# Routing weights applied to each expert's down sums, with router and experts in one block

**Profile.** One profiled execution on the slowest core, in us unless ns is written; L12 is line 12 of the kernel. 1 busy time (PEld: TensorE's weight loads), 2 busy tenths in 40 slices (PEclk: granted clock), 3 DMA queues, 4 the chain that ended last, 5 costly groups with the idle time before them and its releaser, 6 DMA issues. The chain is left out here.

```text
span 711.4 us, 13311 instructions
## 1 busy us (share of the span) xinstructions
PE 602.2 (85%) x3580; PEld 492.3 (69%) x3580; DVE 587.9 (83%) x1282; ACT 454.6 (64%) x1094; POOL 227.9 (32%) x435
## 2 busy tenths in 40 slices
PE   2979889988999999899999336899997689797996
PEld 2757778767887778778787325666666577575885
DVE  4768899878898788998889747899983599979995
ACT  3657777766777677767777125888883356344563
POOL 1553334323333333333335354722132321414000
PEclk9989999999999999999999868999998699998999
DMA  8020000000000000000000002000000220200000
GB/s 255 17 54 2 2 29 3 1 1 0 0 30 0 1 0 0 0 0 1 1 1 1 1 4 82 1 1 0 0 0 1 78 77 2 77 1 0 0 0 29
DMA packets 15342, 13.48 MB, mean 19 GB/s; under 512 B 1984, under 2 KB 14656, under 8 KB 15296
## 3 DMA queue, kind: packets, MB, share of 16 engines
q1 hardware_dynamic: 15072, 12.94, 6.2%
q10 hardware_dynamic: 224, 0.03, 0.0%
HBM read 12.44 MB, written 0.52 MB: 18 GB/s over the span
## 5 line engine op out<-in xcount | busy, mean ns | idle before, releaser
L516 ACT ACTIVATE p_raw<-bank,bias 128x512 f32<-128x512 f32 x128 | 87.7, 688 | 43.1 <-DVE bias L587 39.4
L582 DVE TENSOR_REDUCE neg_max<-bank 128x1 f32<-128x512 f32 x128 | 86.9, 679 | 5.9 <-issue 4.0
L657 POOL TENSOR_SCALAR p_norm<-p_raw,rinv 128x512 f32<-128x512 f32 x128 | 87.0, 692 | 0.1
L606 DVE TENSOR_TENSOR pT_lo<-bank,pT_hi 128x512 fp32r<-128x512 f32 x128 | 82.4, 685 | 3.9 <-issue 2.3
L534 ACT ACTIVATE pT_hi<-bank 128x512 fp32r<-128x512 f32 x128 | 69.7, 599 | 24.9 <-PE bank L439 23.4
L1472 ACT ACTIVATE act_hi<-act_f 128x512 fp32r<-128x512 f32 x56 | 35.4, 632 | 58.9 <-DVE act_f L1515 58.8
L439 PE MATMUL bank<-ident,p_norm 128*128 128x128 f32 x512 | 66.8, 273 | 0.4 <-DVE pT_lo L606 0.4
L439 PEld LDWEIGHTS bank<-ident,p_norm 128*128 128x128 f32 x512 | 59.8, 141 | 9.3 <-issue 1.2
L451 PE MATMUL bank<-pT_hi,vals 128*128 128x256 f32 x256 | 64.9, 286 | 1.5 <-DVE o_lo L598 1.5
L451 PE MATMUL bank<-pT_lo,vals 128*128 128x256 f32 x256 | 64.0, 283 | 0.0
L426 PE MATMUL bank<-keys,q_hi 128*128 128x512 f32 x128 | 54.7, 427 | 3.0 <-ACT p_raw L516 2.8
(11 more groups left out here) (272 smaller groups left out, 1731.3 us busy)
## 6 DMA issues: line engine op xcount, KB each, us to landing
ctx_raw<-in_ctx SPq DMA_DIRECT2D x4, 512.0 KB, 4.7
wkv_raw<-in_L_xattn_Wkv SPq DMA_DIRECT2D x2, 1024.0 KB, 11.1
gu_raw<-in_L_ffn_w_gate SPq DMA_DIRECT2D x4, 448.0 KB, 3.6
gu_raw<-in_L_ffn_w_up SPq DMA_DIRECT2D x4, 448.0 KB, 4.3
dn_raw<-in_L_ffn_w_down SPq DMA_DIRECT2D x4, 448.0 KB, 5.1
wout_raw<-in_L_xattn_Wout SPq DMA_DIRECT2D x2, 512.0 KB, 14.8
x<-in_x SPq DMA_DIRECT2D x1, 512.0 KB, 6.8
wq_raw<-in_L_xattn_Wq SPq DMA_DIRECT2D x1, 512.0 KB, 10.2
```

Source lines behind the costliest of these rows:

```text
L516: act.activation(p_raw[:, h % 2, t, :], s_bank[t][:, :], ACT.Exp, bias=bias[:, h % H, t:t + 1], scale=X_SCALE, accum_out=row_sum[:, h % H, ...
L582: dve.tensor_reduce(neg_max[:, h % H, t:t + 1], s_bank[t][:, :], AX_X, ALU.max, negate=True).then_inc(max_s, 1)
L606: dve.tensor_tensor(pT_lo[:, h % 2, 2 * half:2 * half + 2, :], t_bank[half][:, :].rearrange("p (j n) -> p j n", j=2), f(pT_hi[:, h % 2, 2 ...
L657: pool.tensor_scalar(p_norm[:, h % 2, t, :], p_raw[:, h % 2, t, :], rinv[:, h % H, t:t + 1], 1.0, ALU.mult, ALU.mult).then_inc(p_norm_s, 1)
```

**Starting point.**

| | before |
|---|---|
| time, median of 3 runs | 719.25 us (715.19 to 719.41) |
| span of the profiled execution | 711.4 us |
| TensorE matmul busy | 602.2 us, 85% of the span |
| VectorE (DVE) busy | 587.9 us, 83% |
| ScalarE (ACT) busy | 454.6 us, 64% |
| GpSimd (POOL) busy | 227.9 us, 32% |

**Task.**

```python
x = x + ao @ wo
h = _rmsnorm(x, ln2_w)
probs = softmax(h @ router_w)                       # 8 experts
topv, topi = top_k(probs, 2)
topv = topv / sum(topv)
weights = sum(one_hot(topi, 8) * topv[..., None])   # (tokens, 8)
gate = einsum('bsd,edm->bsem', h, w_gate)           # m = 448
up   = einsum('bsd,edm->bsem', h, w_up)
act  = silu(gate) * up * weights[..., None]
moe  = einsum('bsem,emd->bsd', act, w_down)
return x + moe
```

**Modification.**

`route` and `experts` become one function with one block. `up` is no longer weighed: VectorE multiplies `silu(gate)` directly with the up bank. Each expert's down matmuls of one token half go to a bank of their own, so that the shared slab's down matmul becomes two of 64 rows, one for each expert's bank. VectorE multiplies the finished bank (16 in all) by the routing weights, and GpSimd adds it to a sum in SBUF; at the end the sum is transposed, and the residuals (added on GpSimd) are added to it. The routing weights are transposed once to `wT`, written to DRAM and read back broadcast to all partitions. The gate and up matmuls of the first four slabs are issued before the routing weights are waited for. Four slabs of `act_hi` and `act_lo` are kept instead of two. The loops are unrolled. Gate and up had three banks each, and have three now. The top-2 chain on VectorE (`routing_weights`) is the one of before.

```diff
-def residual(pe, k, c, x, first):
...
-def route(nc, k, dram):
...
-def experts(nc, k, dram, out):
+def route_and_experts(nc, k, dram, out):
...
-        wide_mix = sb("wide_mix", [P, 2, TOK])
-        up_w = sb("up_w", [P, 2, BANK])
+        KEPT, LATE = 4, 4
+        wT = sb("wT", [E, TOK])
+        act_hi, act_lo = sb("act_hi", [P, KEPT, BANK], F32R), sb("act_lo", [P, KEPT, BANK], F32R)
+        y_w, acc = sb("y_w", [P, 2, BANK]), sb("acc", [P, CH, BANK])
+        y_bank = [bank(f"y_bank{i}") for i in range(2)]
...
+        U, UNITS_ALL = CH * SLABS, PAIRS * CH * SLABS
+        YS = PAIRS * CH * 2
+            return n // U, n % U // SLABS, n % SLABS
+
+        def last_slab(i):
+
+            return i // 2 * SLABS + (MIXED, SLABS - 1)[i % 2]
+
+        def sum_done(n):
+
+            place = n % SLABS
+            return 2 * (n // SLABS) + (place == SLABS - 1) if n >= 0 and place in (MIXED, SLABS - 1) else None
...
+            sp.wait_ge(k.split_s, 1)
+            fetch_pair(sp, k, dram, 1)
+            sp.wait_ge(wT_s, CH)
+            sp.dma_start(rows, wT[:, :]).then_inc(rows_out, 16)
+            sp.wait_ge(rows_out, 16)
+            for g in range(PAIRS):
+                for e in (2 * g, 2 * g + 1):
+                    sp.dma_start(wide[:, e, :], rows[e, :].partition_broadcast(P)).then_inc(wide_in[g], 16)
+                if g + 2 < PAIRS:
+                    sp.wait_ge(k.split_s, g + 2)
+                    fetch_pair(sp, k, dram, g + 2)
...
+            def gate_up(n):
+                g, c, s = where(n)
+                if n % U == 0:
+                    pe.wait_ge(k.split_s, g + 1)
+                if n < U and n % SLABS == 0:
+                    pe.wait_ge(lo_s, c + 1)
+                if n < 3:
+                    pe.wait_ge(h2T_s, CH)
+                else:
+                    pe.wait_ge(silu_s, n - 2)
+                    pe.wait_ge(mul_s, n - 2)
+                for which, out in ((0, g_bank[n % 3]), (1, u_bank[n % 3])):
+                    for m, (w, x) in enumerate(((k.gu_hi, h2T_hi), (k.gu_hi, h2T_lo), (k.gu_lo, h2T_hi))):
+                        last = pe.matmul(out[:, :], w[:, g % 2, which, s * P:(s + 1) * P],
+                                         x[:, c * BANK:(c + 1) * BANK], start=m == 0, stop=m == 2)
+                last.then_inc(gu_ps, 1)
+
+            def down(n):
+                g, c, s = where(n)
+                pe.wait_ge(a_lo_s, n + 1)
+                first, second = 2 * (n // SLABS), 2 * (n // SLABS) + 1
+                if s == 0 and first >= 2:
+                    pe.wait_ge(y_out_s, first - 1)
+                if s == MIXED and second >= 2:
+                    pe.wait_ge(y_out_s, second - 1)
+                if n < SLABS and s in (0, MIXED):
+                    pe.wait_ge(wT_s, CH)
+                for m, (w, x) in enumerate(((k.dn_hi, act_hi), (k.dn_hi, act_lo), (k.dn_lo, act_hi))):
+                    if s == MIXED:
+                        pe.matmul(y_bank[0][:, :], w[0:SPLIT, g % 2, s, :], x[0:SPLIT, n % KEPT, :], start=False, stop=m == 2)
+                        last = pe.matmul(y_bank[1][:, :], w[SPLIT:P, g % 2, s, :], x[SPLIT:P, n % KEPT, :], start=m == 0, stop=False)
+                    else:
+                        last = pe.matmul(y_bank[s > MIXED][:, :], w[:, g % 2, s, :], x[:, n % KEPT, :], start=s == 0 and m == 0,
+                                         stop=s == SLABS - 1 and m == 2)
+                last.then_inc(down_ps, 1)
+
+            def weights_first():
+
+                pe.wait_ge(weights_s, 1)
+                for t in range(TT):
+                    last = pe.transpose(w_bank[t // 4][0:E, (t % 4) * P:(t % 4 + 1) * P], weights[:, t, :], k.ident[:, :])
+                    if t % 4 == 3:
+                        last.then_inc(wT_ps, 1)
+
+            def tokens_first(c):
+
+                pe.wait_ge(added_s, YS - (CH - 1 - c) * 2)
+                pe.wait_ge(silu_s, UNITS_ALL)
+                pe.wait_ge(mul_s, UNITS_ALL)
+                for t in range(4):
+                    last = pe.transpose(out_bank[c][:, t * P:(t + 1) * P], acc[:, c, t * P:(t + 1) * P],
+                                        k.ident[:, :])
+                last.then_inc(out_ps, 1)
+
+            for n in range(UNITS_ALL + 2):
+                if n < UNITS_ALL:
+                    gate_up(n)
+                if n == LATE:
+                    weights_first()
+                    for held in range(LATE - 2):
+                        down(held)
+                if n >= LATE:
+                    down(n - 2)
+            for c in range(CH):
+                tokens_first(c)
...
+                act.activation(h2T_hi[:, i * BANK:(i + 1) * BANK], h2T_bank[i][:, :], ACT.Copy).then_inc(hi_s, 1)
+            for i in range(2):
+                act.wait_ge(lo_s, i + 1)
+                act.activation(h2T[:, i * BANK:(i + 1) * BANK], h2T_bank[i][:, :], ACT.Copy).then_inc(h2T_s, 1)
...
+            def head(n):
+                act.wait_ge(mul_s, n + 1)
+                if n >= KEPT:
+                    act.wait_ge(down_ps, n - KEPT + 1)
+                act.activation(act_hi[:, n % KEPT, :], act_f[:, n % 2, :], ACT.Copy).then_inc(a_hi_s, 1)
+
+            for n in range(UNITS_ALL + 1):
+                if n >= 1:
+                    head(n - 1)
+                if n < UNITS_ALL:
+                    silu(n)
+                if n == LATE - 1:
+                    weights_first()
...
+            pool.tensor_tensor(x_sum[:, :, :], k.x1[:, :, :], x2[:, :, :], ALU.add).then_inc(x_sum_s, 1)
+
+            def add(i):
+
+                c = i // 2 % CH
+                pool.wait_ge(y_out_s, i + 1)
+                if i // 2 < CH and i % 2 == 0:
+                    pool.tensor_scalar(acc[:, c, :], y_w[:, i % 2, :], 1.0, 1.0, ALU.mult, ALU.mult).then_inc(added_s, 1)
+                else:
+                    pool.wait_ge(added_s, i)
+                    pool.tensor_tensor(acc[:, c, :], acc[:, c, :], y_w[:, i % 2, :], ALU.add).then_inc(added_s, 1)
+
+            for i in range(YS):
+                add(i)
+                if i % 4 == 3 and i // 4 + 2 < PAIRS:
+                    g = i // 4 + 2
+                    split_pair(pool, k, g, g % 2, (down_ps, (g - 1) * U))
...
-                def weigh(n):
...
-                    last = dve.tensor_tensor(up_w[:, n % 2, :], u_bank[n % 3][:, :], w, ALU.mult)
...
+                dve.tensor_tensor(h2T_lo[:, cols], h2T_bank[i][:, :], f(h2T_hi[:, cols]), ALU.subtract).then_inc(lo_s, 1)
...
+            def product(n):
+                g, c, s = where(n)
+                dve.wait_ge(gu_ps, n + 1)
+                if n >= 2:
+                    dve.wait_ge(a_lo_s, n - 1)
+                dve.wait_ge(silu_s, n + 1)
+                dve.tensor_tensor(act_f[:, n % 2, :], u_bank[n % 3][:, :], gate[:, n % 2, :], ALU.mult).then_inc(mul_s, 1)
+
+            def tail(n):
+                dve.wait_ge(a_hi_s, n + 1)
+                dve.tensor_tensor(act_lo[:, n % KEPT, :], act_f[:, n % 2, :], f(act_hi[:, n % KEPT, :]), ALU.subtract).then_inc(a_lo_s, 1)
+
+            def weigh(i):
+
+                g, c, _ = where(last_slab(i))
+                dve.wait_ge(down_ps, last_slab(i) + 1)
+                dve.wait_ge(wide_in[g], 2 * 16)
+                if i >= 2:
+                    dve.wait_ge(added_s, i - 1)
+                dve.tensor_tensor(y_w[:, i % 2, :], y_bank[i % 2][:, :], wide[:, 2 * g + i % 2, c * BANK:(c + 1) * BANK], ALU.mult)\
+                    .then_inc(y_out_s, 1)
+            def finished(c):
+                dve.wait_ge(out_ps, c + 1)
+                dve.wait_ge(x_sum_s, 1)
+                dve.tensor_tensor(res[:, 4 * c:4 * c + 4, :], by_tile(out_bank[c]), x_sum[:, 4 * c:4 * c + 4, :], ALU.add).then_inc(res_s[c], 1)
+
+            shifted_logits()
+            for n in range(UNITS_ALL + 4):
+                if 1 <= n <= UNITS_ALL:
+                    tail(n - 1)
+                if n < UNITS_ALL:
+                    product(n)
+                if n == 0:
+                    routing_weights()
+                if sum_done(n - 4) is not None:
+                    weigh(sum_done(n - 4))
+            for c in range(CH):
+                finished(c)
```

More of the change, by code:

```diff
@@ new lines, in route_and_experts @@
+        aoT, h2T = sb("aoT", [P, TOK]), sb("h2T", [P, TOK])
+        h2T_hi, h2T_lo = sb("h2T_hi", [P, TOK], F32R), sb("h2T_lo", [P, TOK], F32R)
+        x2, x_sum = sb("x2", [P, TT, D]), sb("x_sum", [P, TT, D])
+        sq, h2 = sb("sq5", [P, TT, D]), sb("h2", [P, TT, D])
+        sum_sq, mean_sq, rrms = sb("sum_sq5", [P, TT]), sb("mean_sq5", [P, TT]), sb("rrms5", [P, TT])
+        logits, expd, probs, pick, pick2, weights = (
+            sb(n, [P, TT, E]) for n in ("logits", "expd", "probs", "pick", "pick2", "weights"))
@@ new lines, in route_and_experts @@
+        top, top_at, top_at_f = sb("top", [P, TT, 8]), sb("top_at", [P, TT, 8], U32), sb("top_at_f", [P, TT, 2])
```

(168 more changed lines are left out.)

117 lines of the change are left out of this document (14 added, 103 removed).

**Effect.** The edit hardly moved the run time (-0.47%).

| | before | after |
|---|---|---|
| time, median of 20 runs each | 718.45 us (714.16 to 722.45) | 714.75 us (713.41 to 717.24) |
| span of the profiled execution | 711.4 us | 712.4 us (its own time 714.17) |
| first gate matmul to the start of the last slab's down matmuls | 568.33 to 703.75: 135.4 us | 565.09 to 704.56: 139.5 us |
| DVE busy | 587.9 us | 569.7 us |
| POOL busy | 227.9 us | 249.7 us |

The ratio is 0.9953, with a 95% interval of 0.9937 to 0.9969: half a per cent faster, where 2% was forecast. So the two spans are not to be subtracted; what follows compares stages.

What follows compares the result with a forecast made beforehand. TensorE was taken as the limit while experts run undisturbed. Gains 12.7 + 7 + 1.8 less 5.4, 1, 2, 1.2, 1.5 and 1 made 9.4 us, plus some 5 for DVE catching up: 15 us off 719.25, 704 us, range 697 to 711.

Steps and rivals of the forecast that it cites:

- the first split: POOL's first split of a pair's weights: holds part of the softmax and top-2 chain on DVE; 1 us given back.
- DVE, with 2.3 instead of three operations per slab, catches up after each disturbance: Expert slabs: DVE now runs at TensorE's pace and would catch up with fewer operations; some 5 us gained.
- the additions: POOL's 16 additions may hold act_lo, but DVE has slack: 1 us lost; POOL's last addition costs 1.2.
- the fifth slab: After the router: product 1 stands behind the 5.2 us softmax and top-2 chain, so this slab starts near 561.
- the start: Router to first slabs: 12.7 us earlier, 1 at first split; less transposes 1, DRAM wait 2, h2T_hi and tail 1.5.
- the middle: Expert slabs: two later splits 3 us each and catching up 5 gained; less down matmuls 5.4, held act_lo 1.
- the end: Kernel's last chain of waits: residual matmuls go, 1.8 us gained; POOL's last addition costs 1.2.
- The later splits: Expert slabs beside POOL's two later splits: one held operation per slab left of two; 3 us back each.
- the spreading stage: After the router: the stage spreading the weights goes, gate and up matmuls start right after the logits, near 553.
- The wait of 2 us for the weights' way through DRAM: After the router: routing weights' way through DRAM adds a wait of some 2 us.
- The 24 extra down matmuls: Expert slabs: 24 more down matmuls for the halves of the shared slabs cost 5.4 us at 0.227 each.
- The strongest way to the other side: Expert slabs: POOL additions and DRAM broadcasts hold act_lo and weighing; DVE limits by 0.4 us a slab, 22 us: 727.

**Why the prediction was wrong.**

The forecast was 704 us, 15 us faster, with a range of 697 to 711; measured were 714.75 us against 718.45, 3.7 us faster.

**The main cause.** The change placed the first split of an expert pair's weights on POOL directly behind the RMS norm's root. There its four operations held DVE's second four `h` operations, each with two SBUF inputs, for 9.50 us instead of 1.14, at a point where nothing else could run. With that split alone moved behind the routing weights the kernel took 706.12 us: 8.6 us of the gain had been lost here. The forecast had seen this split, but charged it against the top-2 chain on DVE and not against the norm ahead of it; it put the start of the gate matmuls near 553 us, and they came at 565.1. With the split moved they came at 555.3.

**The second step that failed: "DVE, with 2.3 instead of three operations per slab, catches up after each disturbance".** Fewer operations gave DVE idle time and hardly any reserve. Product, `act_hi` on ACT, `act_lo` and the next product followed one another in a closed chain of 1.99 us a slab, against 2.08 us of TensorE's. The chain was there before, just as long (products at 697.64, 699.63 and 701.63 us); the operation that was taken away had filled a gap of 0.7 us in which DVE now waited for ACT. So what POOL's 14 new additions held (`act_lo` took 1.83 us beside one instead of 0.69) could hardly be made good, and about 0.6 us of each hold reached TensorE: a slab beside an addition took 2.66 us. The forecast charged the additions with 1 us in the middle and 1.2 at the end. Cut to 8 columns they gave back 11.0 us (703.71 us). That the holds can be made good is shown by a kernel that keeps all additions and splits: with the first split moved, DVE doing each product ahead of the last `act_lo`, ACT each silu ahead of the last `act_hi`, and the down matmuls three slabs behind, it took 694.96 us, against 706.12 with the split moved alone. The exchange of order without the third slab of distance made the kernel slower, 717.80 us. The third slab without the exchange was not run; that it would not be enough is argued and not shown: the chain makes up 0.09 us a slab, an estimate of 4 us over 47 slabs, against 12 holds of 1.14 us, some 13 us.

**A third step: where the fifth slab starts.** The forecast let the top-2 chain begin right after the logits and the fifth slab start near 561 us. But the program puts the first slab's product ahead of that chain, and DVE waited 3.0 us for that slab's gate, whose matmuls ran at half clock. With the norm free the fifth slab came at 565.3 us, in the changed kernel at 575.1.

**The account by stages**, from the two profiled executions. The forecast's terms are put where they belong: the start (12.7 and 1 for the first split, less 1, 2 and 1.5), the middle (6 for the later splits and 5 for catching up, less 5.4 and 1) and the end (1.8 less 1.2).

| stretch | forecast gain | before, after, gain |
|---|---|---|
| up to the router's first matmul | none | 538.5, 540.7: -2.3 us |
| from there to the ninth slab's first gate matmul | 9.2 us | 47.4, 47.2: 0.2 us |
| from there to the last slab's | 4.6 us | 113.0, 111.5: 1.4 us |
| from there to the end | 0.6 us | 12.6, 12.9: -0.3 us |

Together the forecast's terms are 14.4 us, and the traces give 1.0 us of loss, or 1.3 us of gain without the first row, which the change doesn't touch. The 3.7 us are of the medians; the profiled execution of before is one of its quickest, and what makes its times differ is not known.

The 1.4 us of the third row are made up of terms of which the forecast had none right in size, and which partly cancel. The later splits, charged with 3 us of gain each, gave about 5: in excess of quiet slabs they cost 7.6 and 7.3 us before and 2.6 us each after. The unrolled loops gave 2.1 us that the forecast did not have: the loop of before ran its pipeline empty between the second and the third pair of experts. Against this stand 5.9 us of the additions, 2.6 us of the shared slabs, and 1.9 us because a quiet slab took 2.08 us instead of 2.04: matmuls that nothing stopped started 0.231 us apart instead of 0.227, in every kernel with the change. The forecast had put this at nothing, and its cause stays open.

**What was right.** That a product with a PSUM operand isn't held by POOL: beside the split's `gu_lo` it took its 0.68 us. That the spreading stage would go and gate matmuls fill the router's end: with the norm free, the first gate matmul came 13 us earlier in the span than before, 14.4 us counted from the router's first matmul. The wait of 2 us for the weights' way through DRAM did not show: the first weighing waits for no DMA, only the down matmuls wait 1.6 us for the transposed weights.

**A term of the wrong size.** The 24 extra down matmuls were charged at 5.4 us. The two 64-row matmuls of a shared slab start within 0.01 us of each other and run side by side. Timeline of such a slab in a quiet stretch (the kernel of 694.96 us):

```profile
667.81 0.49 PE L1336 MATMUL y_bank<-act_hi,dn_hi 64*128 64x512 f32 x1
667.81 0.49 PE L1337 MATMUL y_bank<-act_hi,dn_hi 64*128 64x512 f32 x1
...
668.70 0.50 PE L1320 MATMUL g_bank<-h2T_hi,gu_hi 128*128 128x512 f32 x1
```

From the last up matmul ahead of them (667.49) to the second gate matmul behind them (669.04) it is 1.55 us, where five steps of 0.23 would be 1.15: 0.4 us a shared slab, worked out for eight of them 3.2 us. The Trainium skill, "TensorE: Matmul & The Clock Gate", Part 3 on packing small matmuls, says that matmuls on different row groups of the array run at the same time; these rows agree.

**The sum of what was measured.** 718.45 less 694.96 is 23.5 us (22.9 against the 717.91 us of the kernel before in the same group of runs): 3.7 of the change as it was made, 8.6 of the norm no longer held, 11.2 of the holds made good. Compared slab by slab, the traces of the kernels of 706.12 and 694.96 us put about 6.6 us of the 11.2 to the additions and 2.9 to the two later splits. The strongest way to the other side that the forecast named, additions that hold `act_lo` until DVE sets the pace, was the mechanism of the second loss; it came with about 11 us instead of 22.

**What to carry to other kernels.**

Before moving an operation of GpSimd earlier, look at what VectorE does at that moment: a split that costs TensorE 2.6 us inside a pipelined loop cost 8.6 us of the kernel's time beside a norm on which everything waited. Taking an operation off an engine makes room only if the engine's other operations aren't a chain through another engine; measure the period from one product to the next and compare it with the limiting engine's, not the busy shares. Price a disturbance by the time from one slab's start to the next, not by the idle time: matmuls at half clock after a stop count as busy. An exchange of order that breaks such a chain moves a result later, and needs as much more distance at its consumer.

**What the runs showed of the hardware.**

- An fp32 operation of DVE with two SBUF inputs waited through an operation of POOL, and DVE got about one such operation in for each of POOL's: the second four `h` operations, 0.34 us each in the free case, took 9.50 us together beside four operations of POOL, the longest of them 4.13 us beside `gu_lo` (3.96 us). Operations with one PSUM input (the product at 617.48 us, the weighing at 622.53 beside `dn_lo`) kept their 0.68 us. The Trainium skill, "SBUF — State Buffer", section "SBUF: two separate sides", describes this as an exclusive lock of a port pair, which a VectorE operation with two SBUF inputs and a GpSimd operation that reads SBUF take for a whole instruction; the rows agree.
- The granted clock was 0.69 from 541 to 550 us of the changed kernel, where TensorE was busy for 5.9 of 9 us, and 0.50, which is 1.2 GHz, from 550 to 560, where it was busy for 0.9 of 10. The router's 16 matmuls took 3.58 us, with the norm held and without; in the kernel before they took 2.66 us, in a stretch (538 to 550 us) with a clock of 0.83 and TensorE busy for 9.3 of 12 us.
- In the kernel before, TensorE stood for 4.12 us in the split (until 611.27 us) and then ran at 1.2 GHz for some 3 us: the matmuls from 611.87 to 614.00 start 0.42 to 0.43 us apart instead of 0.23. In the changed kernel's split the longest stop was 1.92 us and the granted clock stayed at 1.00.
- The end of the kernel got no shorter although 16 residual matmuls went: from the last slab's first gate matmul to the end of the span it is 12.6 us before and 12.9 after. From the timeline of the changed kernel's last 8 us:

```profile
705.19 2.67 POOL L1437 TENSOR_TENSOR acc<-acc,y_w 128x512 f32<-128x512 f32 x2 [7.20 <-DVE y_w L1520]
...
707.92 1.11 PE L1357 MATMUL g_bank<-ident,acc 128*128 128x128 f32 x4 [1.95 <-POOL acc L1437]
```

Two additions of 1.3 us in a row on POOL stand there between the last down matmuls (the last starts at 705.13) and the last transposes (707.92).
